# Four chained graph layers: the engine loops of the last stage written out as straight programs

**Profiler page.** How to read it: one execution, slowest core, us unless ns; L and a number is a source line. 1 busy time by engine, 2 the same in 40 slices (tenths; PEclk the granted TensorE clock), 3 DMA queues, 4 the chain that set the end, 5 groups by cost and what they waited for, 6 DMA issues and landing times.

```text
span 2171.1 us, 43500 instructions
## 1 busy us (share of the span) xinstructions
PE 2087.4 (96%) x14080; PEld 1477.0 (68%) x14080; DVE 1762.4 (81%) x3583; ACT 1346.9 (62%) x1651; POOL 695.9 (32%) x384
## 2 busy tenths in 40 slices
PE   8999899979999999998999999999999999999997
PEld 3444588858888888886666666666666666666664
DVE  5998889958888888875888887878878788788885
ACT  0000377744454454434688887878878788788786
POOL 1222332310000000004634554544454545454421
PEclk9999999989999999999999999999999999999998
DMA  9888799957677776756422222222222222222200
GB/s 366 315 299 294 263 359 363 337 203 264 247 274 258 247 283 251 255 173 207 133 69 83 65 71 90 69 72 59 87 68 82 69 67 90 59 83 64 81 10 5
DMA packets 104538, 365.27 MB, mean 168 GB/s; under 512 B 9088, under 2 KB 31104, under 8 KB 100352
## 3 DMA queue, kind: packets, MB, share of 16 engines
q1 hardware_dynamic: 103680, 362.20, 47.7%
q0 software_dynamic: 768, 2.10, 0.3%
HBM read 353.78 MB, written 10.49 MB: 168 GB/s over the span
## 4 chain that ended last, share of the span: by engine, by line
PE 79%; DVE 9%; issue 5%; POOL 2%; ACT 2%; DMA 1%; DVEq 1%; SPq 1%; ACTq 0%; POOLq 0%
PE turned L806 20%; PE pair L787 11%; PE sums L823 11%; PE pair L622 10%; PE turned L685 5%; PE turned L694 5%; PE sums L694 5%; DVE low L1254 3%; PE pair L589 3%; PE pair L587 3%; PE pair L588 3%; DVE score L1484 1%; PE sums L832 1%; POOL rstd L1086 1%; POOL var_e L1084 1%
## 5 line engine op out<-in xcount | busy, mean ns | idle before, releaser
L806 PEld LDWEIGHTS turned<-ident,score 128*128 128x128 f32 x4096 | 464.6, 143 | 196.4 <-issue 106.6
L806 PE MATMUL turned<-ident,score 128*128 128x128 f32 x4096 | 594.5, 281 | 1.6 <-ACT probt L1042 1.5
L1033 ACT ACTIVATE score<-score,negmax 128x2048 f32<-128x2048 f32 x256 | 515.0, 2012 | 25.5 <-DVE negmax L1534 25.0
L1042 ACT COPY probt<-turned 128x512 f32<-128x512 f32 x704 | 396.9, 588 | 170.1 <-PE turned L806 166.9
L787 PE MATMUL pair<-keys,qs 128*128 128x512 f32 x1024 | 373.2, 446 | 28.5 <-DVE qmax L1484 25.1
L1484 DVE CUSTOM_DVE_ANT_0 score<-pair,mask 128x1024 f32<-128x1024 f32 x256 | 311.9, 1220 | 61.5 <-issue 41.5
L1484 DVE CUSTOM_DVE_ANT_0 score<-pair,xb 128x1024 f32<-128x1024 f32 x256 | 312.0, 1219 | 29.1 <-PE pair L787 16.0
L1084 POOL TENSOR_SCALAR var_e<-mv 128x2 f32<-128x2 f32 (+1 forms) x48 | 38.5, 801 | 884.5 <-DVE mv L1425 463.0
L823 PE MATMUL sums<-probt,xa 128*32 128x256 f32 x4096 | 300.8, 389 | 0.0
L1492 DVE COPY probt<-turned 128x512 f32<-128x512 f32 x320 | 219.6, 686 | 98.9 <-PE turned L806 97.9
L1142 POOL TENSOR_SCALAR mask<-rows 128x1024 bf16<-128x1024 f32 x64 | 232.7, 3636 | 107.7 <-DMA rows<-in_adj_rows 102.4
(11 more groups left out here) (139 smaller groups left out, 2747.3 us busy)
## 6 DMA issues: line engine op xcount, KB each, us to landing
raw<-in_adj_cols SPq DMA_DIRECT2D x128, 1024.0 KB, 4.9
rows<-in_adj_rows SPq DMA_DIRECT2D x32, 2048.0 KB, 7.7
cols<-in_adj_cols SPq DMA_DIRECT2D x128, 512.0 KB, 4.3
rows<-in_adj_rows SPq DMA_DIRECT2D x128, 512.0 KB, 4.4
qs<-q_dram SPq DMA_DIRECT2D x128, 64.0 KB
q_dram<-q_out SPq DMA_DIRECT2D x8, 512.0 KB, 4.2
rest_in<-rest_dram SPq DMA_DIRECT2D x16, 256.0 KB, 2.7
xa<-in_x SPq DMA_DIRECT2D x4, 512.0 KB, 10.7
```

The source lines that it names most:

```text
L806: mm = pe.transpose(turned[slot][:, m * P:(m + 1) * P], score[s % 2][:, t * P:(t + 1) * P], ident[:, :])
L1033: act.activation(score[s % 2][:, m], score[s % 2][:, m], ACT.Exp, bias=negmax3[:, s % 2:s % 2 + 1], accum_out=den3[:, h, half_, i:i + 1]). ...
L1042: act.copy(probt[:, 4 * q:4 * q + 4, i * P:(i + 1) * P], turned[take[s % STEPS, q][1] % 2][:, :].rearrange("p (m n) -> p m n", m=4))\
```

**Starting point.**

| what | value |
|---|---|
| median of 3 runs | 2173.41 us (2171.64 to 2175.96) |
| the profiled execution | 2173.09 us, span 2171.1 us |
| PE busy | 2087.4 us, 96% of the span |
| DVE busy | 1762.4 us, 81% |
| ACT busy | 1346.9 us, 62% |
| POOL busy | 695.9 us, 32% |
| granted TensorE clock, mean | 0.983 |
| last stage | from about 1042 us to the end |

**Computes.**

```python
q = (x @ Wq + bq).reshape(n, H, C)            # n 4096, H 4, C 32
k = (x @ Wk + bk).reshape(n, H, C)
v = (x @ Wv + bv).reshape(n, H, C)
attn = jnp.einsum('nhc,mhc->hnm', q, k) / np.float32(np.sqrt(C))
mask = adj == 0.0
neg = jnp.where(mask[None], -jnp.inf, attn)
m = jnp.max(neg, axis=-1, keepdims=True)
e = jnp.where(mask[None], 0.0, jnp.exp(neg - jnp.where(all_inf, 0.0, m)))
denom = jnp.sum(e, axis=-1, keepdims=True)
alpha = e / jnp.where(denom == 0.0, 1.0, denom)
out = jnp.einsum('hnm,mhc->hnc', alpha, v)
...
beta = jax.nn.sigmoid(jnp.concatenate([out, x_r, out - x_r], axis=-1) @ Wb)
return beta * x_r + (1.0 - beta) * out
```

**Change tried.** The loops of all five engines in the last stage become Python loops, so that each block has its own instructions, with block numbers, addresses and semaphore values as constants. The order of the operations on each engine, the buffers and the waits are the same. Layer 2 (through `lagged`) and the projections are as before.

```diff
@@ sync @@
             step3(0)
-            with sp.Fori(1, HC - 1) as jj:
+            for jj in range(1, HC - 1):
                 step3(jj)
             step3(HC - 1)
@@ tensor @@
             for s in range(STEPS):
                 step3(0, s)
-            with pe.Fori(1, HC) as jj:
+            for jj in range(1, HC):
                 for s in range(STEPS):
                     step3(jj, s)
@@ scalar @@
             for s in range(STEPS):
                 step3(0, s)
-            with act.Fori(1, HC) as jj:
+            for jj in range(1, HC):
                 for s in range(STEPS):
                     step3(jj, s)
             for s in (0, 1, 2, 4):
@@ gpsimd @@
             step3(0, 0)
-            with pool.Fori(0, (HC - 2) // 2) as t:
+            for t in range((HC - 2) // 2):
                 step3(2 * t + 1, 1)
                 step3(2 * t + 2, 0)
             step3(HC - 1, 1)
@@ vector @@
             for jj in range(2):
                 for s in range(STEPS):
                     step3(jj, jj, s)
-            with dve.Fori(1, HC // 2) as t:
+            for t in range(1, HC // 2):
                 for b in range(2):
                     for s in range(STEPS):
                         step3(2 * t + b, b, s)
```

**After the run.** Run time went down by 1.7%.

The changed kernel takes 2136.15 us (median of 4 runs, 2132.45 to 2137.68) against 2173.41 us (2171.64 to 2175.96): ratio 0.9825, 95% interval 0.9808 to 0.9842. It is 37 us faster; the prediction was 2138.

The account below looks back on a forecast made before the run. TensorE was taken to bound the last stage; removing VectorE's six jumps (34.5 us) and about a microsecond of a longer pair, 35.5 us, gave 2173.4 - 35.5 = 2137.9, predicted as 2138 us, range 2131 to 2151.

Parts of the forecast that it names:

- TensorE bounds the stage: Last stage, 1233 to 1303 us: TensorE was said to set the pace, busy 69.64 of 70 us at granted clock 1.00.
- Each jump costs about 5.7 us, read from the distance of the bodies' starts and not from the gap itself: VectorE's last-stage loop: second body's start to third's, jump included, 139.75 us; first body without jump 134.0 us.
- Six jumps and one slow pair make 35.5 us, all of it on the path: VectorE's last-stage loop: six jumps 34.5 us; pair of blocks ending in 1726 about a microsecond longer; the change removes all.
- The other engines' jumps cost nothing: Last stage: no issue piece stands at other engines' jumps, one per block for TensorE and ScalarE.
- Straight code is fetched in time: Last stage: added instruction fetches stall nothing; VectorE's blocks 0 and 1, called straight, wait only 2.0 us for issue.
- The rival forecast: Some engine outruns its fetch, stalling 5.7 us in each of 14 written-out blocks: 44 us more, 2218 us; slower given 0.03.
- Constant waits shorten VectorE's own work, but TensorE hides it: Last stage: constant waits shorten VectorE's issue, hidden by TensorE; no size was given.

**Why the prediction was right.**

The gain is VectorE's alone. Its loop of the last stage had a body of 557 instructions, two blocks of 256 rows, and at each of its six backward jumps the engine stood still for 5.2 to 5.7 us while its code was fetched again, which cost 5.7 us of kernel time each and 34.3 us in all. With that loop alone written out the kernel took 2135.8 us, as with all five (2136.2); with the other four written out and VectorE's kept it took 2178.1, against 2172.7 for the kernel before in the runs beside it (2173.4 in the first ones).

- *TensorE bounds the stage.* Right: it was busy 69.64 of 70 us in a stretch without a jump and is 69.88 of 70 now, and a block without a jump takes 66.9 us in both kernels.
- *Each jump costs about 5.7 us, read from the distance of the bodies' starts and not from the gap itself.* Right: the six blocks with a jump took 72.4 to 72.8 us, 5.7 us over 66.9 on the mean. TensorE idled for only 3.3 to 3.8 us of it, since it had work ahead; the rest lay mostly in its clock. Behind the first gap it ran 4 us at a granted 0.57, near its lower level of 1.2 GHz, after standing still, and eight transposes took 1.81 us where they had taken 1.04. TensorE's idle time alone, 25.1 us that fell to 3.3, would have given 22 us of the 37. About 13 us more lay in the clock, an estimate from its mean granted share (0.983 over 2171.1 us before, 0.989 over 2135.0 us after).
- *Six jumps and one slow pair make 35.5 us, all of it on the path.* The sum came out: the traces show 34.3 us for the jumps, forecast as 34.5, and 1.8 us for the slow block, forecast as about one. That block took 68.7 us because the clock stayed low for longer behind its gap (0.67 over 1590 to 1600 us). The medians differ by 37.3 us, 1.8 more than forecast, and the runs of the changed kernel spread over 5 us, so this remainder isn't evidence of anything.
- *The other engines' jumps cost nothing.* Right, and the runs give a reason that the prediction didn't have: the length of the body decides, and neither the engine nor the stage. With VectorE's body cut to one block of 283 instructions (GpSimd's loop cut too, and one mask read by all the blocks of the loop, which changes the output) it jumped 13 times and the kernel took 2140.2 us, with 0.22 us behind a branch and no refetch. With TensorE's body made three blocks long, 3934 instructions in place of 1314, TensorE idled for 4.2 to 5.0 us at each of four jumps and the kernel took 28 us more than the changed one.
- *Straight code is fetched in time.* The conclusion held: 1.1 MB more of TensorE's code came in 16 KB packets without a wait. The row behind it was misread: half of the stretch from 1042 to 1305 us that was named as straight code on VectorE is the first pass through its loop body, and the 2.0 us of waiting for issue all lie in that half. The straight blocks, up to 1171 us, have none. The rival forecast, a stall in each written-out block and 2218 us, did not occur.
- *Constant waits shorten VectorE's own work, but TensorE hides it.* Right: VectorE's issue waits between 1172 and 2077 us fell from 48.4 to 0.6 us, of which only the pieces at the jumps were worth time.

The Trainium skill, page "Runtime: NRT & Kernel Launch", section "Instruction fetch mechanics", puts an engine's instruction memory at 32 KiB for most engines and 128 KiB for TensorE, which is 512 and 2048 instructions. The runs lie on both sides of both figures: bodies of 283 and 309 instructions on VectorE and of 1314 on TensorE jump freely, bodies of 557 and of 3934 stall. The Trainium skill says in the same section that a taken branch whose target isn't in the current window of two pages must fetch it before going on, and gives 16 KiB, or 256 instructions, as the block in which code is refilled. Two such blocks are 512 instructions, which fits VectorE's bodies, but TensorE's body of 1314 instructions is more than five blocks and jumped freely, so for TensorE the measurement decides against a window of two. The packets of TensorE's queue are of 16 KB, but those of the queue that VectorE's loop used are of 8 KB (62 packets, 0.51 MB), and there too the measurement decides. The lengths between 309 and 557, and between 1314 and 3934, were not tried.

**What to carry to other kernels.**

Look behind the branch of each engine's loop: if the next instruction comes 4 to 6 us later and instruction packets arrive in every pass, the body is too long for the engine, and either a shorter body or straight code removes the stall. Here halving VectorE's body (and GpSimd's with it), with every loop kept, took 2140.2 us against 2172.7, 32 of the 37 us. That kernel read one mask in all the blocks of the loop; a correct one would have to choose the mask buffer at run time, which was not tried. Price such a gap by the distance between equal points of the loop and not by the idle time, because the clock that TensorE loses adds to it (3.3 to 3.8 us of idle time became 5.7 here); and write out only the loop that stalls.

**What the hardware showed that was not expected.**

- VectorE's refetch took longer when the programs of the other four engines were straight: 6.2 to 6.3 us at each jump against 5.2 to 5.7, and the kernel was 0.23% slower than before. In three of the six gaps no code packet of TensorE moved, so waiting behind those is not the reason; the cause was not separated.
- With VectorE looping over one block and no refetch, a block still took 67.2 us against 66.9 with VectorE straight. TensorE's extra wait stands in the middle of the block and comes once before the first jump, while TensorE is busy without a break around the jumps; so it is not shown to be a cost of the jump. One jump per block on TensorE and ScalarE cost nothing that can be seen (66.8 to 67.1 us with them, 66.8 to 67.2 without).
- A jump of TensorE that idled it for 4.2 to 5.0 us cost about 7 us. VectorE's jumps, which stopped VectorE for 5.2 to 5.7 us, cost 5.7, because TensorE had work ahead and idled for only 3.3 to 3.8 us of each.
